# One PSUM pool of eight banks, four query stacks, a rebuilt head and a new order of work in a fused cross-attention and FFN kernel

### What does this kernel compute?

```python
q = rope((layernorm(x) @ Wq).reshape(b, n, 32, 8), pos)
k, v = split(ctx @ Wkv);  k = rope(k, pos)
w = softmax(einsum('bqhd,bkhd->bhqk', q, k) / sqrt(8))
x = x + einsum('bhqk,bkhd->bqhd', w, v) @ Wout + bout

h = layernorm(x)
shared = square(relu(h @ up_w)) @ down_w            # 256 -> 1024 -> 256
moe = (h @ expert_weight) * top2(h @ gate_w).sum()
x = x + layernorm(shared + moe) * gamma + beta
```

### What was edited?

Every engine's list is a new one, and the code around it is made to allow it. The parts:

- **PSUM.** The three sets become one list of eight banks `ps`; each entry of `PE_ORDER` names its bank or banks behind "@", and each bank has its own semaphore `bank_free`.
- **Stacks.** `qstack` has one buffer for each batch (four), `kstack` still two. S uses all 32 rows of a strip, as the rows for the maxima are still zero then. The two maximum parts stand in rows 14 and 30 of each strip, and "sM" is one DMA. The copies into the stacks become single entries ("sc", same number of DMAs), four of them on ACT's queue. The buffers for the rotary products are separate for keys and queries.
- **Head.** ACT writes the sine directly over all 128 columns (two "sin", no "spr"), fills `kstack` 0 with ones, and issues the loads of pos, the first x tile and Wq. "id" entries are transposes of the identity into a bank (51 in all: 3, 9, 12, 2, 12 and 13). POOL fills `qstack` 2 and 3 later, among the "mh". The loads of up and down stand behind the copies of batch 0.
- **Other engines.** "nm2" goes from POOL to DVE for all tiles, 9 of the 16 squares run on DVE (2 before). "fin" writes into `x_sb`, from which the result is stored.
- **Order.** In PE's list several MT and several bursts now stand side by side; before the last burst that has S stand dn.0 and seven halves of up (before: dn.0, dn.1 and six), the other down products stand behind all bursts.

The diff, cut to its core:

```diff
 PE_ORDER = """
-cT.0 V.0 TR.0 K.0 xT.0.0 cT.1 xT.0.1 Q.0.0 TR.1 TR.2 Q.0.1 xT.1.0 TR.3 K.1 V.1 cT.2 B.0.1 Q.1.0 B.0.2 xT.2.0
-B.0.3 K.2 MT.0 B.0.4 B.0.5 B.0.6 MT.1 B.1.7 Q.2.0 xT.3.0 B.2.8 MT.2 B.3.9 PV.0 B.4.10 MT.3 B.5.11 PV.1 MT.4
+id.3 cT.0@0 id.9 TR.0@1 id.12 K.0@2 xT.0.1@3 xT.0.0@4 id.2 Q.0.1@5 Q.0.0@6 V.0@1 cT.1@0 TR.1@3 id.12 V.1@4 K.1@2
+cT.2@5 TR.2@6 TR.3@1 id.13 B.0.1@30 B.0.2@26 B.0.3@54 B.0.4@07 B.0.5@13 K.2@2 B.0.6@46 xT.1.0@1 MT.0@5 Q.1.0@6
+MT.1@4 B.1.7@1570 B.2.8@3465 MT.2@7 B.3.9@1045 PV.0@3 B.4.10@7604 xT.2.0@3 MT.3@5 B.5.11@1607 PV.1@3 B.6.12@4512
+MT.4@6 Q.2.0@3 B.7.13@0746 PV.2@2 B.8.14@5173 MT.5@0 xT.3.0@4 B.9.15@2650 PV.3@7 B.10.16@1302 o.0@6 MT.6@5
...
+B.32.38@7140 PV.14@5 B.33.39@6370 PV.15@1 B.34.40@5243 W.2@0 MT.17@6 MT.18@1 V.3@7 o.3@5 MT.19@4 dna.0@2
...
+B.51.57@1340 PV.24@2 B.52.58@6571 B.53.59@0342 aT.5@6 up0.3@1 MT.28@0 B.54.60@6257 PV.25@3 B.55.61@4016
+B.56.62@7253 PV.26@0 B.57.63@1734 PV.27@5 B.58.64@2061 W.5@3 MT.30@7 MT.29@5 o.6@4 up1.3@0 MT.31@6 B.59.0@21
+B.60.0@53 B.61.0@74 B.62.0@60 PV.28@1 B.63.0@25 B.64.0@04 aT.6@6 E.2@5 x2T.4@0 dna.1@4 W.6@6 dna.2@2 dnb.1 dnb.2
...
 DVE_ORDER = """
+ang bn1.0.1 bn1.0.0 nm1.0.0 nm1.0.1 dK.k.0 pad.k.0 dQ.q.0.1 dQ.q.0.0 lo.k.0 pad.q.0.0 bn1.1.0 pad.q.0.1 bn1.2.0
+dK.k.1 bn1.3.0 rd.0.3 rd.0.2 rd.0.0 rd.1.3 rd.0.1 rd.2.2 rd.1.2 rd.2.1 rd.2.0 rd.1.1 rd.1.0 lo.k.1 rd.2.3
...
 ACT_ORDER = """
+ldpos ldx.0.0 probe ldwq stackk.0 wpermk sin.0 wpermq aTR.0 acT.0 sin.1 axT.0.1 axT.0.0 hi.k.0 aV.0 aTR.1
+hi.q.0.0 acT.1 sc.q.0.0.0 sc.q.0.0.1 hi.q.0.1 sc.q.0.0.2 sc.q.0.0.3 exptab aTR.2 acT.2 aV.1 hi.k.1 aTR.3 axT.1.0
...
 POOL_ORDER = """
-ident stackq.0 stackk.0 vconst.0 vconst.1 rs1.0.0 rs1.0.1 stackq.1 rs1.1.0 stackk.1 nm1.1.0 rs1.2.0 nm1.2.0
+ident stackq.0 vconst.0 rs1.0.1 rs1.0.0 vconst.1 stackk.1 lo.q.0.0 stackq.1 lo.q.0.1 pad.k.1 rs1.1.0 rs1.2.0
+nm1.1.0 mh.0 rs1.3.0 xb.0 mh.1 stackq.3 mh.2 stackq.2 nm1.2.0 mh.3 xb.2 mh.4 xb.1 nm1.3.0 mh.5 xb.3 pad.q.2.0
...
 SP_ORDER = """
-ldc.0 ldwkv ldx.0.0 ldx.0.1 ldwq ldc.1 ldx.1.0 ldwout ldexpert ldup lddown ldc.2 ldx.2.0 ldc.3 ldx.3.0 ldvec
-shi.k.0 slo.k.0 slo.q.0.0 shi.q.0.0 shi.q.0.1 slo.q.0.1 shi.k.1 slo.k.1 shi.q.1.0 sM.0 slo.q.1.0 sM.1 sM.2 sM.3
...
-sM.17 shi.k.3 shi.q.3.0 sM.18 slo.k.3 slo.q.3.0 out.0 sM.19 sM.20 sM.21 sM.22 sM.23 sM.24 sM.25 sM.26 sM.27
+ldwkv ldc.2 ldc.0 ldx.1.0 ldx.0.1 ldc.1 ldx.2.0 ldwout ldc.3 ldx.3.0 sc.k.0.0 sc.k.0.1 sc.k.0.3 sc.k.0.4
+sc.k.0.5 sc.k.0.2 sc.q.0.0.4 sc.q.0.0.5 sc.q.0.1.0 sc.q.0.1.3 sc.q.0.1.4 sc.q.0.1.1 sc.q.0.1.2 ldvec sc.q.0.1.5
+ldexpert lddown sc.k.1.3 ldup sc.k.1.1 sM.0 sc.k.1.2 sc.k.1.0 sc.k.1.5 sM.1 sc.k.1.4 sM.2 sc.q.1.0.0 sc.q.1.0.2
...
+sc.q.3.0.3 sM.10 sc.k.2.5 sc.k.2.2 sc.q.3.0.2 sc.q.3.0.5 sM.11 sM.12 sM.13 sM.14 sM.15 sM.16 sc.k.3.2 sc.k.3.3
+sc.k.3.4 sc.k.3.0 sc.k.3.1 sc.k.3.5 sM.18 sM.17 sM.19 sM.20 sM.21 sM.22 out.0 sM.23 sM.24 sM.26 sM.25 sM.27
...
-    NS, NST, NBG = 3, 3, 2
-    MROW = Q - 2
+    NBANK = 8
+    MROW = 14
+    WARM = 7
...
+    for e, banks in zip(pe_order, banks_of(PE_ORDER)):
+        for unit, bank_no in zip(units_of(e), banks, strict=True):
+            BANK[unit], TURN[unit] = bank_no, used[bank_no]
+            used[bank_no] += 1
...
         def bg(e):
-            return ps_bg[TURN[e] % NBG]
+            return ps[BANK[e]]
         def emptied(ins, e):
-            return ins.then_inc(bg_free[TURN[e] % NBG], 1)
+            return ins.then_inc(bank_free[BANK[e]], 1)
...
+        def to_stack(eng, e, waited):
...
+                eng.wait_ge((hi_ready if high else lo_ready)[job(e[:-1])], 1)
+                eng.wait_ge(const[at], 1)
+                if b >= len(stacks):
+                    eng.wait_ge(st_full, max(ST_NO[M, i] for M in range(T * NM * (b - 1)) for i in range(HG)) + 1)
+            source = (hi if high else lo)[w]
+            eng.dma_start(stacks[at][2 * copy + half::8, :, n].bitcast(f32), source[:, half, n].bitcast(f32))\
+                .then_inc(k_sent[b] if w == "k" else q_sent[b, e[3]], 16)
...
                 elif what == "sM":
                     taken(sp, ("MT", M))
-                    for part in range(2):
-                        sp.dma_start(qstack[b % 2][MROW + part::Q, 2 * m:2 * m + 2, tile(t)].bitcast(f32),
-                                     mT[M % 2][2 * HG * part:2 * HG * (part + 1), :].bitcast(f32))\
-                            .then_inc(m_sent[M % 2], 16)
+                    sp.dma_start(qstack[b][MROW::Q // 2, 2 * m:2 * m + 2, tile(t)].bitcast(f32), mT[M % 2][:].bitcast(f32))\
+                        .then_inc(m_sent[M % 2], 16)
...
+                elif what == "stackk":
+                    act.activation(kstack[e[1]][:], ones[:].unsqueeze(2).broadcast_to((P, G, N)), ACT.Copy)\
+                        .then_inc(k_const[e[1]], 1)
                 elif what == "sin":
                     act.wait_ge(arg_ready, 1)
-                    act.activation(trig[:], arg[:], ACT.Sin).then_inc(trig_ready, 1)
-                elif what == "spr":
...
+                    u = slice(0, T) if e[1] == 0 else slice(T, U)
+                    act.activation(trig[:, u, :, :].rearrange("p u s (r g) -> p (u s r) g", g=G),
+                                   arg[:, u, :, :, :].rearrange("p u s i a -> p (u s i a)").unsqueeze(2)
+                                   .broadcast_to((P, (u.stop - u.start) * 2 * Q // 2, G)), ACT.Sin).then_inc(trig_ready, 1)
...
             def begin(e):
-                k = TURN[e]
-                if k >= NBG:
-                    pe.wait_ge(bg_free[k % NBG], k // NBG)
+                if TURN[e]:
+                    pe.wait_ge(bank_free[BANK[e]], TURN[e])
...
             def plain(M, i, s):
-                rows = slice(Q * i, Q * i + MROW)
-                return pe.matmul(ps_s[S_NO[M, i] % NS][:, s * N:(s + 1) * N], qstack[b % 2][rows, 2 * m + s, tile(t)],
-                                 kstack[b % 2][rows, 2 * m + s, :], start=(s == 0), stop=(s == 1))
+                return pe.matmul(bg(("S", M, i))[:, s * N:(s + 1) * N], qstack[b][strip(i), 2 * m + s, tile(t)],
+                                 kstack[b % 2][strip(i), 2 * m + s, :], start=(s == 0), stop=(s == 1))
...
+                elif what == "id":
+                    for _ in range(e[1]):
+                        pe.transpose(ps[WARM][:, 0:P], ident[:], ident[:])
```

More of the change, by code:

```diff
@@ L17 @@
[L17 to L21, removed]
@@ L35 @@
[L35 to L39, removed]
@@ new lines, in jobs_before, with tiles_of @@
+    def jobs_before(e):
+        return [j for j in JOBS[e[1]] if j[1] == e[2] - 1]
+    NTH, counted = {}, {}
+    for e in dve_order + act_order + pool_order:
+        NTH[e] = counted.setdefault(e[0], 0) + 1
+        counted[e[0]] += 1
+    def tiles_of(e):
+        if e[0] in ("rs2", "rs3"):
+            return e[1], e[1] + 1
+        b, p = e[1], e[2]
+        return (p, p + 1) if b == 0 else (T * b, T * (b + 1))
+    BN_AT = {}
+    for k, e in enumerate(dve_order):
+        if e[0] in ("bn1", "bn2", "bn3"):
+            for u in range(*tiles_of(e)) if e[0] == "bn1" else (e[1],):
+                BN_AT[int(e[0][2]) - 1, u] = (k, u)
@@ L305, in square, with squared, square_done, square_wait @@
+        def squared(u, j):
+            return square_ready[j][u % 2], u // 2 + 1
+        def square_done(eng, u, j):
+            eng.wait_ge(*squared(u, j))
+        def square_wait(eng, u):
             if u >= 2:
                 filled(eng, ("dn", u - 2))
-            h = whole[j][:]
-            eng.tensor_tensor(inner[u % 2][:, 4 * j:4 * j + 4, :], h, h, ALU.mult).then_inc(square_ready[j], 1)
+        def order_wk(eng, copy):
+            eng.wait_ge(ld_wkv, 16)
+            for half in range(2):
+                to = wk_rows[:, half, :].rearrange("p (i a g) -> p i a g", i=HG, a=4)
+                of = wkv[:, 0:D].rearrange("p (i g a x) -> p i a g x", i=HG, g=G, a=4)[..., half]
+                copy(to, of).then_inc(wk_ready, 1)
@@ L310, in norm, with order_wq @@
+        def order_wq(eng, copy):
+            eng.wait_ge(ld_wq, 16)
+            for k in range(KC):
+                for half in range(2):
+                    to = wq_rows[:, k, half, :].rearrange("p (i a g) -> p i a g", i=HG, a=4)
+                    of = wq[:, k, :].rearrange("p (i g a x) -> p i a g x", i=HG, g=G, a=4)[..., half]
+                    copy(to, of).then_inc(wq_ready, 1)
         def norm(eng, to, source, i, u):
@@ L365, in _ @@
+                if str(what).startswith("ld"):
+                    load(sp, e)
+                elif what == "sc":
+                    to_stack(sp, e, waited)
                 elif what == "sM":
@@ L397, in _ @@
                 if what == "ident":
+                    pool.memset(ones[:], 1.0).then_inc(ones_ready, 1)
                     link(pool.memset(neg_half[:], -0.5))
@@ L837, in _ @@
                     b, t, m = place(M)
-                    pe.wait_ge(st_free, max(ST_NO[M, i] for i in range(HG)) + 1)
+                    taken(pe, LAST_EX[M])
                     taken(pe, ("V", b))
```

485 lines of the change are left out of this document (236 added, 249 removed).

### What did one profiled run look like?

One profiled execution on the slowest core, in us unless ns is written; L12 is line 12 of the kernel. 1 busy time (PEld: TensorE's weight loads), 2 busy tenths in 40 slices (PEclk: granted clock), 3 DMA queues, 4 the chain that ended last, 5 costly groups with the idle time before them and its releaser, 6 DMA issues.

```text
span 235.7 us, 6725 instructions
## 1 busy us (share of the span) xinstructions
PE 204.8 (87%) x2448; PEld 164.7 (70%) x2448; DVE 139.7 (59%) x284; ACT 122.1 (52%) x281; POOL 97.0 (41%) x180
## 2 busy tenths in 40 slices
PE   3279674987998998999889999999999999899990
PEld 2157442765777777877667887887878988687980
DVE  3866786477896586867844378678700630346224
ACT  4475230377787766756844477766661047203300
POOL 8573899750125156282005224402470340173202
PEclk9999996599999999999965799999999999999999
DMA  6698664100002620000640000000000000001001
GB/s 183 179 381 220 144 165 105 36 6 3 5 7 64 163 54 3 6 5 22 161 117 1 3 4 7 4 6 6 24 1 3 22 27 3 0 3 45 0 0 46
DMA packets 15935, 13.15 MB, mean 56 GB/s; under 512 B 2848, under 2 KB 15520, under 8 KB 15904
## 3 DMA queue, kind: packets, MB, share of 16 engines
q1 hardware_dynamic: 14864, 12.73, 18.8%
q10 hardware_dynamic: 1040, 0.01, 0.2%
HBM read 5.13 MB, written 1.05 MB: 26 GB/s over the span
## 4 chain that ended last, share of the span: by engine, by line
PE 69%; POOL 7%; DVE 7%; SPq 4%; issue 4%; ACT 4%; DMA 3%; POOLq 0%; DVEq 0%; ACTq 0%
PE ps_bg L742 25%; PE ps_bg L844 11%; PE ps_st L768 11%; PE ps_bg L892 10%; PE ps_bg L736 7%; PE ps_s L757 4%; SPq L364 4%; ACT probs L552 2%; POOL x2n L311 2%; DVE ang L606 1%; DMA qstack<-mT 1%; POOL rstd L392 1%; DMA pos_sb<-in_fside_BxSx 1%; POOL xn L311 1%; DVE by_sin L650 1%
## 5 line engine op out<-in xcount | busy, mean ns | idle before, releaser
L666 DVE TENSOR_REDUCE mneg<-ps_s 128x2 f32<-128x512 f32 x128 | 82.2, 684 | 33.2 <-PE ps_s L757 32.4
L552 ACT ACTIVATE probs<-ps_st 128x512 f32<-128x512 f32 x128 | 71.2, 593 | 24.3 <-PE ps_st L768 24.0
L768 PE MATMUL ps_st<-qstack,kstack 32*128 32x128 f32 x512 | 48.2, 296 | 4.1 <-ACT probs L552 2.2
L768 PEld LDWEIGHTS ps_st<-qstack,kstack 32*128 32x128 f32 x512 | 37.4, 195 | 18.1 <-issue 13.0
L757 PE MATMUL ps_s<-kstack,qstack 30*128 30x256 f32 x256 | 36.3, 344 | 3.4 <-DVE mneg L666 1.8
L844 PE MATMUL ps_bg<-probs,vaug 128*32 128x128 f32 x1024 | 35.9, 284 | 0.1
L742 PE MATMUL ps_bg<-x2nT,up 128*128 128x128 f32 x256 | 33.5, 288 | 1.2 <-ACT moe L578 1.0
L742 PEld LDWEIGHTS ps_bg<-x2nT,up 128*128 128x128 f32 x256 | 31.4, 200 | 2.9 <-ACT moe L578 1.2
L844 PEld LDWEIGHTS ps_bg<-probs,vaug 128*32 128x32 f32 x1024 | 27.4, 113 | 3.5 <-issue 0.7
L892 PE MATMUL ps_bg<-down,inner 128*128 128x256 f32 x128 | 28.9, 380 | 0.0
L447 POOL TENSOR_SCALAR mnat<-mneg 128x8 fp32r<-128x8 f32 x32 | 6.6, 207 | 52.9 <-DVE mneg L666 52.4
(11 more groups left out here) (90 smaller groups left out, 247.1 us busy)
## 6 DMA issues: line engine op xcount, KB each, us to landing
kstack<-hi_k SPq DMA_DIRECT2D x16, 128.0 KB, 2.5
qstack<-hi_q SPq DMA_DIRECT2D x12, 128.0 KB, 2.5
up<-in_L_ffn_up_w SPq DMA_DIRECT2D x1, 1024.0 KB, 7.0
down<-in_L_ffn_down_w SPq DMA_DIRECT2D x1, 1024.0 KB, 9.2
kstack<-lo_k SPq DMA_DIRECT2D x8, 128.0 KB, 2.6
qstack<-mT SPq DMA_DIRECT2D x64, 4.0 KB
result<-fin SPq DMA_DIRECT2D x8, 128.0 KB, 1.7
x_sb<-in_x SPq DMA_DIRECT2D x3, 256.0 KB, 6.8
```

The costliest lines, as they stand in the source:

```text
L552: act.activation(probs[M % NPROBS][:, i, :, :, :], ps_st[k % NST][:].rearrange("p (s t n) -> p s t n", s=2, t=T), ACT.Exp, scale=SCALE).th ...
L666: dve.tensor_reduce(mneg[M % NNEG][:, i, :], ps_s[k % NS][:].rearrange("p (s k) -> p s k", s=2), AX.X, ALU.max, negate=True).then_inc(s_fr ...
L768: return pe.matmul(ps_st[ST_NO[M, i] % NST][:, at:at + P], kstack[b % 2][strip(i), 2 * m + s, tile(k)], qstack[b % 2][strip(i), 2 * m + s, ...
```

### How fast was the old version?

| | us |
|---|---|
| median of 3 runs | 232.65 |
| lowest and highest run | 231.01, 232.68 |
| span of the profiled execution | 235.7 |
| PE busy in the span | 204.8 (87%) |
| DVE, ACT, POOL busy | 139.7, 122.1, 97.0 |
| mean granted clock of TensorE | 0.948 |

### What happened to the run time?

New time over old: 0.950, so faster.

The changed kernel takes 221.54 us (median of 4 runs, 219.89 to 223.40) where the kernel before took 232.67 beside it: ratio 0.950, 95% interval 0.943 to 0.957. That is 11.1 us less, not 17.95. Forecast 214.7, range 208 to 224: the sign and the range held, the sum did not. The profiled execution has a span of 218.9 us and a time of 220.73, so a time is a span and 1.8 us; the profiled execution of before, with its span of 235.7, was then some 237.5 us long, 4.9 over the median and not 3.1.

A forecast was written before the change was run, and what follows sets the result against it. The prediction saw single-step chains, then POOL, bounding the start, and PE's work, idle time and clock from 40.7 us on. Gains of 9.5 + 1.6 + 6.85 = 17.95 us took 232.65 to 214.7, range 208 to 224.

The forecast's parts named there:

- The head to the first S: Start to first burst of S: 23.0 us instead of 27.69, 4.7 earlier, from angles, clock, normalisations and query copies.
- the 2.6 for the angles: Head: DVE's angle copy ends some 2.6 us earlier, with fewer POOL memsets ahead of it.
- the 2 for the copies: Head: batch 0's query copies shared by SP and ACT, two or three issues off the path, worth about 2 us.
- The first ST: First S to first ST: 9.0 us for 13.0, so first ST at 32.0, 8.7 earlier.
- the 9.5 at the first "o": Total gain from the start to "o" of tile 0: about 9.5 us earlier than before.
- Low clock early: First ST to first "o": 19.5 us for 20.3, likeliest with 1.2 GHz once; without it 12.5 gained instead of 9.5.
- 61 to 119: PE's idle 1.58 us before ST of M 18 goes, as fewer copies hold sM back: gain 1.6 us.
- 119 to 133: Stretch of 13.7 us at half clock returns to full clock without idle PE ahead: gain 6.85 us.
- The rest: Normalisations and squares on DVE, pooled banks, single-DMA sM, later down products, unchanged end: nothing taken.
- DVE did not set the pace: Rival: some 10 us more on DVE makes it pace the loop; price 7, 221.7 us, chance 0.18.
- The slower rival: Waits in the mixed order pause PE repeatedly, each followed by half clock, price 6.85; four give 242; chance 0.10.
- the rival on the head: Identity transposes leave the clock or delay K and Q; only 4 of 9.5 us reach first "o": 220.2, chance 0.12.

The follow-up runs named there:

- SP list mended: Kernel before, only sM of M 18 and M 19 moved ahead of key and query copies in SP's list: ratio 0.982 (0.972 to 0.993).
- The probe: Changed kernel with one identity transpose put ahead of 28 bursts, 14 behind another burst and 14 behind a PV: 224.56 us, one run.
- the POOL list: Changed kernel, up and down loads early, POOL's xb and query-stack fills later among the mh, sM 8 and 9 ahead of two key copies: 0.912, then 0.918.
- the moved memsets: On top of early loads and the POOL list, POOL's vaug 1 constants and kstack 1 fill wait for DVE's two batch 0 normalisations: ratio 0.920.

### Why was the prediction right or wrong?

**The head to the first S** (23.0 forecast, 24.20 measured). The angle copy is free as foreseen, and ACT's fill takes 1.89, the value taken. But "dK" was to start near 11.2 and started at 13.04: the angles won 2.7 us and K 0 none, since the twelve identity transposes in front hold it until 11.70. At the first S the transposes are worth 0.9 us, not 1.5. "In the new order both of batch 0 stand beside POOL's memsets, so I take 1.5 us lost": DVE lost 2.4 (3.15 against 0.74), of which 1.1 reach the first S. What is then left of the miss, some 1 us, lies in the 2.6 for the angles or the 2 for the copies; the runs do not say in which. The rule of the Trainium skill named there ("SBUF — State Buffer", section "Who interferes with whom") agrees for this instruction and a memset; the 14 us more on DVE that the prediction estimated by it for nm2 and the squares do not show, as DVE's whole busy time rose by 6.3.

**The first ST** (32.0 forecast, 41.62 measured). This is one step that failed: "The loads of up and down now are issued close ahead of this 'sM'; I take nothing, at most 2 us." With the loads elsewhere the first ST starts at 34.63, so they cost 7.0 us here, and 8.9 of the 9.5 at the first "o" (61.12; 52.27 with early loads; 51.5 forecast). The 2 us cover what SP lost at the issues (2.1); the landing time of two loads of 1 MB (9.2 and 12.4 us) was the number to look for, and it stands nowhere in the sum.

**Low clock early** (once, at a price of 3 us, which is 6 us at half clock, forecast; 17.1 us at half measured, 35.8 to 52.9). One stretch, as said, and it begins in the hole. But the hole is not shown to be its cause. The run with nine transposes ahead of K 0 has no such hole (its one pause of over 1 us is the 2.38 ahead of the first S), and PE is busy 16.1 of 17.1 us at half clock:

```profile
26.30:43.40 17.10, 16.09 (x110) 11.45 (x108) 13.42 (x24) 5.83 (x14) 7.29 (x14) 0.50 0.38 100
```

Every kept trace has between 6.8 and 24 us at half clock somewhere between 26 and 53 us; what brings it there stays open.

**61 to 119.** "Gain 1.6 us" is right: no wait at M 18 is left in the changed kernel, and the kernel before with its SP list mended loses its pause too.

**119 to 133.** "With no idle PE ahead of it the clock should stay: gain 6.85." Both profiles without the pause show it, and still it was not a gain of this size: at least six of the 29 executions of before have no room for this stretch. Taking a sum from one long execution off the median of others counted it in full. And a pause and the low clock do not go together as the forecast had it: 1.05 and 1.40 us left the clock at 1.00, as did the 0.77 of the earlier trace rows, while with the early loads 3.4 us at half came 1.9 us after a pause of 0.88 (and after one of 0.83 with the loads on ACT):

```profile
67.53 0.39 PE L824 MATMUL ps<-qstack,kstack 32*128 32x128 f32 x2 [0.88 <-DMA qstack<-mT]
...
69.40:72.80 3.40, 3.40 (x20) 2.47 (x18) 2.41 (x5) 1.80 (x5) 0.40 (x2) 0.50 0.61 167
```

**The rest** (0 forecast, 9.5 us measured). The kernel before with the mended list and the changed one both run at full clock from the first "o" on, so their steps can be set side by side: 167.3 us to the end in the one, 157.8 in the other. Idle PE gives 1.9 of it (5.1 and 3.2 us), the end behind the start of the last step (the second half of the last down product) 0.4, and 7.2 are steps of PE that take less from start to start (154.9 and 147.6 in sum, idle time left out). The other step that failed is "The change keeps all of them, so ... cost 129 us in both kernels". Worked out over all of them from the two traces: MT 0.20 to 0.15, "o" 0.57 to 0.46, x2T 0.34 to 0.25, up halves 1.92 and 1.88 to 1.84 and 1.80, ST bursts 0.62 to 0.47, mixed bursts 0.64 to 0.63; PV and the halves of down hardly move (1.00, 1.75). Two MT side by side and two up halves side by side, in the changed kernel:

```profile
96.61 0.39 PE L795 MATMUL ps<-ident,mnat 128*16 128x128 f32 x2
...
200.52 3.73 PE L801 MATMUL ps<-x2nT,up 128*128 128x128 f32 x32
```

The second MT of a pair costs 0.11 us (the modelled ends make one alone 0.28 long), where an MT between bursts took 0.21. This is what the new order buys: fewer changes between PE's 32-row bursts and its 128-row products. The probe shows the price of one change; that the whole 7.2 us are such changes follows from where the steps got shorter, and was not tried by undoing the order part by part. The Trainium skill has the mechanism in "TensorEngine Tiling (Array Packing)", section "Key Properties": changing the tiling mode drains TensorE. It gives no price; the probe gives 0.26 to 0.3 us.

The eight banks were not separated from the order that needs them, and the dense products behind the bursts were not moved alone; neither was tried. DVE did not set the pace: PE's waits in the changed kernel name it once, with 0.3 us in the head. The slower rival's chain of pauses did not come. Of the rival on the head the effect came and not the reason: nothing of the 9.5 us reached the first "o", but the transposes did bring the full clock (first recorded at 11.9 us), and it was the loads. PE was to be busy over 92% of the span and was 88%.

So the forecast's 17.95 were 9.5 + 1.6 + 6.85, and by the steps of the profiles about 0 + 1.6 + 9.5 = 11.1 were won. That this is the difference of the medians to the digit is luck, because the low clock differs between executions: the granted clock is 0.925 to 0.956 in the four of the changed kernel and 0.958 in the mean of the 29 of before. By the clock that is missing times the span that is some 13 us lost against some 10, an estimate. The range held by luck too: it was stretched to rivals of which none came as told (220.2 and 221.7 stand near the 221.54). With the loads early the time is 214.3, beside the 214.7 of the forecast, by errors that cancel: the 6.85, which most likely was not there in full, and the 9.5, which nobody foresaw.

The best version here is the changed kernel with the two loads early (ratio 0.918, 3.3% under the changed kernel); the POOL list and the moved memsets on top of it stay within its interval.

### What carries over to other kernels?

Price a load that is moved by its landing time, and look at which small transfer on the critical path is issued in that time: two loads of 1 MB made a transfer of 8 KB take 8.7 us, and 7.6 when they came from another queue. A step's duration belongs to its place: put steps of PE with the same tiling side by side, and take durations from neighbours of the same kinds. Before a low-clock stretch of one profile is counted as a gain, look whether the granted clock of the other executions has room for it.
